# Second graph layer: the kept score blocks serve directly as transposed probabilities

### What is the reference?

```python
h = relu(layernorm(x))
node_att = softmax(h @ node_w, axis=0)          # one weight per node
hh = h @ edge_w
e = hh @ hh.T                                   # symmetric scores, 2048 x 2048
e = where(adj > 0, e, -9e15)
edge_att = softmax(e, axis=1)
out = x + (adj * (node_att * edge_att)) @ (h @ weight) + bias
```

### What was edited?

- A row i now forms only its own blocks j >= i: own span of the mask, own exponential, own transposes by quarter.
- The blocks j > i of row i, masked with the transposed adjacency (`mask_t0`, `mask_t1`, new loads), are written by VectorE to `kept` in an order by column block. Block (j, k) there is already the transpose that row k needs. They are no longer sent through TensorE.
- For row k VectorE subtracts the row maximum from its kept blocks (the maximum is spread along the free axis by one TensorE transpose of a broadcast column), ScalarE applies the exponential and writes `pt_hi`, GpSimd writes `pt_lo`.
- The row maximum of k needs the kept blocks too: VectorE keeps a running maximum over them by column (`first_max`, `col_max`), and one TensorE transpose turns it.
- The row sum comes from two columns of ones behind the support (`s_hi`, width 258). The products are three of 258, 256 and 258 columns, in place of one of 512 and one of 256.
- The node softmax uses two TensorE transposes and VectorE reductions, without GpSimd. The addition of the bias to x on GpSimd no longer stands behind these.

```diff
-                    for j in range(4 * c, min(4 * c + 4, i)):
-                        last = nc.tensor.transpose(ps[:, c, t * P:(t + 1) * P], kept_strip(j, i, i + 1).squeeze(1),
-                                                   ident[:, :])
...
+            def keep_half(i, h):
+                    if h == 1:
+                        last = nc.vector.tensor_tensor(
+                            kept[:, k0 - HALF:, i, :], strips[:, k0 * P:k1 * P].rearrange("p (t n) -> p t n", n=P),
+                            w[:, 0:k1 - k0, :], ALU.add)
+                    else:
+                        for k in range(k0, k1):
+                            last = nc.vector.tensor_tensor(kept_column(k, i, i + 1).squeeze(1),
+                                                           strips[:, k * P:(k + 1) * P], w[:, k - k0, :], ALU.add)
...
+            def column_maxima(j):
+                    nc.vector.tensor_tensor(col_max[:, k0:k1, :], before, kept[:, k0:k1, j, :], ALU.max
+                                            ).then_inc(colmax_ready, 1)
...
+            def kept_minus_max(i, q):
+                j0, j1 = kept_chunk(i, q)
+                w = kept_column(i, j0, j1)
+                dve.wait_ge(mbc_done, i)
+                nc.vector.tensor_tensor(w, w, ps[:, row_bank(i), 0:P].unsqueeze(1).broadcast_to([P, j1 - j0, P]),
+                                        ALU.add).then_inc(sub_ready, 1)
...
+            def kept_exp(i, q):
+                w = kept_column(i, *kept_chunk(i, q))
+                act.wait_ge(sub_ready, chunk_count(i, q))
+                nc.scalar.activation(w, w, ACT.Exp).then_inc(kexp_ready, 1)
+            def kept_hi(i, q):
+                act.wait_ge(kexp_ready, chunk_count(i, q))
+                act.wait_ge(quarter_done, 4 * (i - 1) + q + 1)
+                nc.scalar.copy(pt_hi[:, j0:j1, :], kept_column(i, j0, j1)).then_inc(khi_ready, 1)
...
+                    pool.wait_ge(khi_ready, chunk_count(i, q))
+                    nc.gpsimd.tensor_tensor(pt_lo[:, j0:j1, :], kept_column(i, j0, j1),
+                                            pt_hi[:, j0:j1, :].bitcast(f32), ALU.subtract).then_inc(klo_ready, 1)
...
+                nc.tensor.transpose(ps[:, row_bank(i), 0:P], found, ident[:, :]).then_inc(colt_done, 1)
...
+                nc.tensor.transpose(ps[:, row_bank(i), 0:P], neg_max[:, i % 2:i % 2 + 1].broadcast_to([P, P]),
+                                    ident[:, :]).then_inc(mbc_done, 1)
...
+                if 4 * q < i:
+                    pe.wait_ge(klo_ready, chunk_count(i, q))
+                if 4 * q + 4 > i:
+                    pe.wait_ge(ptlo_ready, own_quarter_count(i, q))
+                    nc.tensor.matmul(o[:, 0:DX], pt_hi[:, j, :], s_hi[:, j, :], start=(j == 0), stop=False)
+                    nc.tensor.matmul(o[:, 0:D], pt_hi[:, j, :], s_lo[:, j, :], start=False, stop=False)
+                    last = nc.tensor.matmul(o[:, 0:DX], pt_lo[:, j, :], s_hi[:, j, :], start=False,
+                                            stop=(j == NT - 1))
...
                 for q in range(4):
                     quarter_products(i, q)
                     if n < NT and q == (1 if n < HALF else 0):
                         spread_maximum(n)
```

More of the change, by code:

```diff
@@ L109, in build_two_graph_blocks @@
             ew = sb("ew", [P, EW, 2, GN], f32, l0)
+        kept = sb("kept", [P, NT - HALF, NT - 1, P])
         hh_hi = sb("hh_hi", [P, KD, N], f32r)
         hh_lo = sb("hh_lo", [P, KD, N], f32r)
[L114 to L118, removed]
+        s_hi = sb("s_hi", [P, NT, DX], f32r)
+        w1_split = ExitStack()
+        with w1_split:
+            w1_hi = sb("w1_hi", [P, KD, 2 * D + 2], f32r, w1_split)
+            w1_lo = sb("w1_lo", [P, KD, 2 * D + 2], f32r, w1_split)
         pt_hi = sb("pt_hi", [P, NT, P], f32r)
         pt_lo = sb("pt_lo", [P, NT, P], f32r)
-        kept_b = sb("kept_b", [P, 11 + 10 + 9 + 8, P])
-        row_max2 = sb("row_max2", [P, 2, 2])
+        s_lo = sb("s_lo", [P, NT, D], f32r)
+        first_max = sb("first_max", [P, P])
+        col_max = sb("col_max", [P, HALF, P])
+        mask = sb("mask", [P, NAT, HALF, P])
+        mask_t0 = sb("mask_t0", [P, HALF - 1, P])
+        mask_t1 = sb("mask_t1", [P, HALF, P])
+        em = sb("em", [P, 2, N])
+        row_max3 = sb("row_max3", [P, 2, 3])
         neg_max = sb("neg_max", [P, 2])
-        row_sum = sb("row_sum", [P, 2])
         row_rsum = sb("row_rsum", [P, 2])
-        row_flag = sb("row_flag", [P, 2])
+        row_flag = sb("row_flag", [P, NT])
         row_coef = sb("row_coef", [P, 2])
-        o_part = sb("o_part", [P, 2, D])
         o_sb = sb("o_sb", [P, 2, D])
@@ L174, in build_two_graph_blocks @@
         s1_done, s1_hi, s1_lo, v_ready = sem("s1_done"), sem("s1_hi"), sem("s1_lo"), sem("v_ready")
-        vmax_s, vgmax_s, vneg_s, vexp_s, vgsum_s, vr_s, natt_ready = (
-            sem("vmax_s"), sem("vgmax_s"), sem("vneg_s"), sem("vexp_s"), sem("vgsum_s"), sem("vr_s"),
+        vmax_s, vspread_s, vneg_s, vexp_s, vgsum_s, vr_s, natt_ready = (
+            sem("vmax_s"), sem("vspread_s"), sem("vneg_s"), sem("vexp_s"), sem("vgsum_s"), sem("vr_s"),
             sem("natt_ready"))
-        mask_loaded = [sem("mask_loaded0"), sem("mask_loaded1")]
+        mask_loaded = [sem(f"mask_loaded{n}") for n in range(NAT)]
+        mask_t_loaded = [sem("mask_t_loaded0"), sem("mask_t_loaded1")]
         mask_ready = sem("mask_ready")
+        mask_t_ready = sem("mask_t_ready")
+        first_ready = sem("first_ready")
+        ones_ready = sem("ones_ready")
+        colmax_ready, colt_done = sem("colmax_ready"), sem("colt_done")
+        mbc_done, sub_ready = sem("mbc_done"), sem("sub_ready")
+        kexp_ready, khi_ready, klo_ready = sem("kexp_ready"), sem("khi_ready"), sem("klo_ready")
+        cmr_ready = sem("cmr_ready")
         kept_ready = sem("kept_ready")
@@ L199, in z_rows, with halves, half_count, own_span @@
             return em[:, n % 2, 0:GT * D].rearrange("p (t d) -> p t d", t=GT)
[L201 to L208, removed]
+        def halves(i):
+            return (0, 1) if i < HALF else (1,)
+        def half_count(i, h):
+            return sum(len(halves(n)) for n in range(i)) + len([g for g in halves(i) if g <= h])
+        def own_span(i, h):
+            return max(i, h * HALF), (h + 1) * HALF
         def kept_span(i, h):
@@ L216, in kept_count, with kept_column, strip_slot, strip_turn @@
             return sum(k0 < k1 for k0, k1 in (kept_span(n, g) for n, g in spans))
+        def kept_column(i, j0, j1):
+            if i >= HALF:
+                return kept[:, i - HALF, j0:j1, :]
+            at = NT - 1 - i
+            return kept[:, HALF - 1 - i, at + j0:at + j1, :]
+        def strip_slot(i, h):
+            return h if i < HALF else i % 2
+        def strip_turn(i, h):
+            strips = [(n, g) for n in range(NT - 1) for g in range(2) if kept_span(n, g)[0] < kept_span(n, g)[1]]
+            return [u for u in strips if strip_slot(*u) == strip_slot(i, h)].index((i, h))
+        def strip_before(i, h):
+            strips = [(n, g) for n in range(NT - 1) for g in range(2) if kept_span(n, g)[0] < kept_span(n, g)[1]]
+            return [u for u in strips if strip_slot(*u) == strip_slot(i, h)][strip_turn(i, h) - 1]
+        def kept_chunk(i, q):
+            return 4 * q, min(4 * q + 4, i)
+        def chunk_count(i, q):
+            return sum((n + 3) // 4 for n in range(i)) + q + 1
+        def own_quarters(i):
+            return range(i // 4, 4)
+        def own_quarter_count(i, q):
+            return sum(len(own_quarters(n)) for n in range(i)) + q - i // 4 + 1
+        def row_bank(i):
+            return 0 if i < HALF else i % 2
         def kview(w):
@@ L252, in _, with load_mask, load_mask_t @@
             sp.wait_ge(x1_kept, NG)
-            for t in range(2):
-                sp.dma_start(mask[:, t, :], adj_v[t]).then_inc(mask_loaded[t], 16)
-            for i in range(NT + 1):
-                if i + 2 < NT:
-                    sp.wait_ge(em_ready, 2 * i + 2)
-                    sp.dma_start(mask[:, i % 2, :], adj_v[i + 2]).then_inc(mask_loaded[i % 2], 16)
+            def load_mask(i, h):
+                m = half_count(i, h) - 1
+                k0, k1 = own_span(i, h)
+                if m >= NAT:
+                    sp.wait_ge(em_ready, m - NAT + 1)
+                sp.dma_start(mask[:, m % NAT, 0:k1 - k0, :],
+                             adj_v[i][:, k0 * P:k1 * P].rearrange("p (t n) -> p t n", n=P)
+                             ).then_inc(mask_loaded[m % NAT], 16)
+            def load_mask_t(i, h):
+                k0, k1 = kept_span(i, h)
+                if k0 < k1:
+                    s = strip_slot(i, h)
+                    if i > 0:
+                        sp.wait_ge(kept_ready, kept_count(*strip_before(i, h)))
+                    sp.dma_start((mask_t0, mask_t1)[s][:, 0:k1 - k0, :],
+                                 adjt_rows[i][:, k0 * P:k1 * P].rearrange("p (t n) -> p t n", n=P)
```

(226 more changed lines are left out.)

174 lines of the change are left out of this document (62 added, 112 removed).

### What did one profiled run look like?

The page is one execution under the profiler, slowest core; times in us unless marked ns, Lnnn a source line. Parts: engine busy times, 40 slices in busy tenths (PEclk is TensorE's granted clock), DMA queues, the critical chain, the costliest instruction groups (busy, mean ns, idle before and its releaser), DMA issues.

```text
span 422.4 us, 7168 instructions
## 1 busy us (share of the span) xinstructions
PE 398.4 (94%) x2832; PEld 371.0 (88%) x2832; DVE 292.1 (69%) x583; ACT 261.8 (62%) x348; POOL 36.2 (9%) x49
## 2 busy tenths in 40 slices
PE   0799999999999999999999896999999999999996
PEld 0699999999999999999889785888888898889985
DVE  3786489998997999796996436354555555555663
ACT  0354598886976878672656663366566666665551
POOL 3130000100010022001020008000000000000000
PEclk9999999999999999999999996999999999999999
DMA  7863024463335142000050222133233333333000
GB/s 232 233 184 99 2 62 140 103 196 99 99 100 157 41 132 66 1 2 2 0 201 0 101 99 64 61 112 113 102 112 113 112 112 113 113 112 111 16 12 25
DMA packets 18362, 39.68 MB, mean 94 GB/s; under 512 B 2592, under 2 KB 7968, under 8 KB 16288
## 3 DMA queue, kind: packets, MB, share of 16 engines
q1 hardware_dynamic: 8800, 22.55, 15.3%
q0 software_dynamic: 8448, 16.78, 13.6%
q10 hardware_dynamic: 1088, 0.00, 0.1%
HBM read 37.23 MB, written 2.10 MB: 93 GB/s over the span
## 4 chain that ended last, share of the span: by engine, by line
PE 85%; issue 6%; DVE 5%; DMA 1%; ACT 1%; POOL 1%; SPq 0%; DVEq 0%; POOLq 0%; ACTq 0%
PE ps L226 18%; PE ps L971 14%; PE ps L869 7%; PE ps L870 7%; PE ps L884 7%; PE ps L886 7%; PE ps L885 7%; PE ps L975 7%; PE ps L958 6%; PE ps L942 3%; DMA w_raw<-in_L_gnn_W_gcnb_dram 1%; PE ps L827 1%; DVE stage_lo L526 1%; POOL x_sb L316 1%; DVE z_sb L636 0%
## 5 line engine op out<-in xcount | busy, mean ns | idle before, releaser
L971 PE MATMUL ps<-s_hl,pt_hi 128*128 128x512 f32 x256 | 94.3, 406 | 0.0
L458 ACT CAST pt_hi<-ps 128x512 fp32r<-128x512 f32 x64 | 34.8, 589 | 66.1 <-PE ps L958 66.1
L884 PE MATMUL ps<-ab_hi,e_hi 128*128 128x258 f32 x256 | 72.4, 283 | 0.0
L885 PE MATMUL ps<-ab_lo,e_hi 128*128 128x256 f32 x256 | 72.1, 282 | 0.0
L886 PE MATMUL ps<-ab_hi,e_lo 128*128 128x258 f32 x256 | 72.1, 281 | 0.0
L975 PE MATMUL ps<-s_hl,pt_lo 128*128 128x256 f32 x256 | 69.9, 283 | 0.0
L870 PE MATMUL ps<-ab_lo,adj_ring 128*128 128x258 f32 x256 | 61.8, 282 | 0.0
L869 PE MATMUL ps<-ab_hi,adj_ring 128*128 128x258 f32 x256 | 61.8, 282 | 0.0
L971 PEld LDWEIGHTS ps<-s_hl,pt_hi 128*128 128x128 f32 x256 | 48.9, 191 | 10.5
L767 DVE SCALAR_TENSOR_TENSOR o_part<-ps,row_coef,x_sb 128x256 f32<-128x256 f32 x16 | 7.7, 484 | 64.2 <-PE ps L971 54.8
L734 DVE CUSTOM_DVE_ANT_0 em<-ps,mask 128x1024 f32<-128x1024 f32 x32 | 39.0, 1219 | 18.5 <-issue 16.8
(11 more groups left out here) (116 smaller groups left out, 725.4 us busy)
## 6 DMA issues: line engine op xcount, KB each, us to landing
adj_ring<-in_adj_t_dram POOLq DMA_DIRECT2D x16, 1024.0 KB, 5.5
mask<-in_adj_dram SPq DMA_DIRECT2D x16, 1024.0 KB, 4.8
x_sb<-in_x_dram SPq DMA_DIRECT2D x4, 512.0 KB, 7.4
out_dram<-o_sb SPq DMA_DIRECT2D x16, 128.0 KB, 1.7
w_raw<-in_L_gnn_W_sa_dram SPq DMA_DIRECT2D x1, 256.0 KB, 4.9
a_bc<-in_L_gnn_a_sa_dram SPq DMA_DIRECT2D x1, 256.0 KB, 5.4
w_raw<-in_L_gnn_W_gcnb_dram SPq DMA_DIRECT2D x1, 256.0 KB, 5.8
w_raw<-in_L_gnn_edge_w_dram SPq DMA_DIRECT2D x1, 256.0 KB, 6.8
```

The costliest lines, as they stand in the source:

```text
L884: nc.tensor.matmul(ps[:, t, 0:DX], hi, ab_hi[:, j, 0, 0:DX], start=(j == 0), stop=False)
L885: nc.tensor.matmul(ps[:, t, 0:D], hi, ab_lo[:, j, 0, 0:D], start=False, stop=False)
L971: return nc.tensor.matmul(ps[:, 6 + i % 2, :], pt_hi[:, j, :], s_hl[:, j, :, :], start=(j == 0), stop=(j == NT - 1))
```

### What were the times without the change?

| engine | busy us | share of the span |
|---|---|---|
| PE (TensorE matmuls) | 398.4 | 94% |
| PEld (weight loads, overlapping) | 371.0 | 88% |
| DVE (VectorE) | 292.1 | 69% |
| ACT (ScalarE) | 261.8 | 62% |
| POOL (GpSimd) | 36.2 | 9% |

### What was expected?

The prediction took TensorE to bound the second layer: 424.4 us, minus 27 for transposes, minus 6.5 for the row 1 stall, plus 9 for new waits, gives about 400 us, range 392 to 411.

### Faster or slower?

Run time went down by 5.5%.

The changed kernel takes 400.96 us (median of 4 runs, 399.97 to 401.8), the kernel before 424.15 us beside it. The ratio is 0.945, with a 95% interval of 0.943 to 0.9469: 23.2 us faster. The profiled execution has a span of 398.6 us.

The account below looks back on a forecast made before the run.

Parts of the forecast that it names:

- TensorE sets the pace, the others wait for it; 208 transposes fewer are worth 27 us: Second layer: TensorE is busy almost without a gap, so 208 fewer transposes save 27 us.
- The size of a transpose: TensorE, second layer: eight transposes take 1.03 us, so each was priced at 0.13 us.
- The products, set at no change: TensorE's products in the second layer: same total width, a pair steps by 0.35 us, so no change in time.
- The stall at row 1: Late GpSimd bias additions idle TensorE 4.0 us, half-clock restart about 2.5 more; starting them earlier saves 6.5 us.
- New waits: TensorE in the second layer's rows: about half a microsecond of new waits per row, 9 us in all.
- The chain from the spread maximum through ScalarE and GpSimd: Per ready chunk, VectorE to GpSimd: 3.1 us against 4.2 us of remaining products and next scores; nearly fits.
- the feared other side: In-order chain falls behind products; TensorE waits some 2.5 us in each of 15 rows, about 428 us; slower 0.06.
- VectorE's work: VectorE, second layer: net plus 15 to 20 us, to 8 or 9 us per row, under TensorE's in most rows.

### Why was the prediction right in the time, and wrong in a step on the way?

The prediction was 400 us, in a range of 392 to 411; the measured time is 400.96 us. The pieces of its sum did not all hold, and part of the agreement is luck.

**"TensorE sets the pace, the others wait for it; 208 transposes fewer are worth 27 us": this step failed as it was argued.** With 208 transposes alone left out of the old kernel (their blocks then hold stale values) the time fell by only 5.0 us, to 419.3. The old row had a second bound right under the first: VectorE, in its program's order, waited for the last product of a row, finished the row, masked the next and split it, before TensorE could go on. That loop takes 9.8 us per row. Before the change TensorE needs 9.8 to 11 us in the rows 7 to 13, so the loop stayed hidden: in the late rows TensorE showed 10.00 us busy of every 10. The prediction didn't name the loop, nor that the change opens it; the saving came out because the change does.

**The main cause of the 23.2 us is a pair: 208 transposes fewer on TensorE, worth 21 to 23 us, and late rows (8 to 15 of 0 to 15) whose products no longer wait for VectorE's chain, so that these steps count.** In the changed kernel the first products of a late row are those of the kept blocks, whose probabilities were made ready during the row before; TensorE has them to do while VectorE masks, takes the maximum and splits the own blocks. With one wait added that makes the kept products of rows 8 to 15 wait for the own blocks, and no other work, the changed kernel took 417.0 us, 16.0 us more, and TensorE stood idle 13.0 us ahead of those products. This takes back about what rows 8 to 15 had gained through the change, 16.0 us. Reordering VectorE in the old kernel shows the same from the other side: 423.9 us with the order alone, 419.3 us with the transposes alone, 409.9 us with both.

**That TensorE binds the changed kernel** was shown: 240 transposes put back into it as dead work cost 26.6 us, all of their time. So the steps saved count in full there, which is why a sum made of TensorE's steps alone came out near the measured time.

**The size of a transpose** was set at 0.13 us, from eight that took 1.03 us. That time includes the end of the last one. From the start of the eight to the start of what follows are 0.79 us (320.98 to 321.77 us), 0.10 each; the dead ones cost 0.111 each. 208 are 21 to 23 us, not 27. The products, set at no change, step by 0.36 us for three where the pair stepped by 0.35: some 1.5 us in 256.

The Trainium skill says of matmul busy time that it is a bad measure of how close a kernel is to its limit, as matmuls are pipelined (Trainium Kernel Development and Optimization, Performance Expectations). The trace agrees: TensorE's share is 94% before and after, while the time fell by 5.5%.

**The stall at row 1**, where the first finished row waited for the bias additions on GpSimd, was put at 6.5 us. With the additions moved early alone, rows 0 and 1 took 25.0 us and not 31.5: 6.4 us. The prediction had not seen that the place of GpSimd's reductions matters elsewhere: in that run they stood last, row 0's first product came 5.0 us later, and only 2.0 us were left. The change drops the reductions, and the first transpose of the program starts at 11.11 us, as before (11.07).

**New waits** were allowed 9 us, half a microsecond per row. TensorE's recorded waits from 225 us on are 6.2 us, where the kernel before had 2.1 us besides the stall, and they are not spread: 3.0 us in the opening, where row 1 waits for the kept blocks of row 0, 1.6 and 0.8 us for low parts, 0.8 us for GpSimd. The chain from the spread maximum through ScalarE and GpSimd keeps up, so the feared other side, 2.5 us in each of 15 rows, did not come. VectorE's work grew by 24 us (292.1 to 316.1), where 15 to 20 were expected.

A sum with the measured sizes: 21 to 23 us of transposes and 6.4 us of the stall, less 4.1 us of waits (6.2 that came, 2.1 that went) and 1.5 us of products, is 22 to 24 us; 23.2 were measured. The prediction's 27 for the transposes is 4 to 6 us too much, and its 9 for all that goes against them 3 us too much. They err in opposite directions, and that they nearly cancel is luck.

What stays open: the kernel before with 208 transposes fewer and VectorE's order changed still needed 9.0 us per row in rows 8 to 14, where the changed kernel needs 7.65. In that run the exponential of a late row begins only when ScalarE has converted a whole row of the mask (1.92 us, from 376.37 us on), and itself takes 2.0 us for the 2048 columns; TensorE's waits end with it or with the low parts. How much of the difference is the overlap and how much the shorter masking and exponential of the own blocks was not separated.

### What carries over to other kernels?

Before you count steps saved on a busy engine as time, look for the longest wait of the other engines inside one round of the loop (here VectorE's 3.5 to 5 us for the last product): if their work after that wait, plus the busy engine's part that must come first, is about as long as the round, the saving ends there. An in-order engine that waits for the result of its own round should get that work one round later, and the busy engine should have something ready from the round before to begin with. Price a pipelined instruction from start to start, not by the busy time of a run of them.

### What did the hardware show that was not expected?

GpSimd's partition reductions take 0.4 us each, but gaps go with them that are far longer. In the kernel before, the bias additions behind them began after 7.95 us of idle time that no recorded wait explains ("issue"). With the reductions behind the additions there were 5.72 us of it ahead of the first reduction, of which 2.1 passed before its operand was ready (at 235.89 us), and 10.46 us at the program's start, where the kernel before has 0.33. The Trainium skill speaks of about 6 us, with no instruction in the profile, for the first call of a freshly loaded GpSimd routine (GPSIMD Engine Reference, Instruction dispatch). The three gaps are of that order; that code loading makes them was not tested.

VectorE's running maximum in the changed kernel, which reads two operands from SBUF, took 1.22 us for 1024 columns in most rows, but 2.23 and 1.95 us in two where GpSimd worked all the while (at 299.67 and 310.68 us). Masking, which reads PSUM and one SBUF operand, took 0.82 us for 640 columns both with GpSimd at work throughout (at 353.0 us) and without it (at 267.4 us). The Trainium skill states that GpSimd shares its SBUF interfaces with VectorE, with contention for VectorE instructions of two SBUF inputs (GPSIMD Engine Reference, Specifications). The trace agrees, and it shows which of the two pays:

```profile
288.29 1.21 DVE L887 TENSOR_TENSOR col_max<-col_max,kept 128x1024 f32<-128x1024 f32 x1
288.52 2.12 POOL L393 TENSOR_TENSOR pt_lo<-kept,pt_hi 128x512 fp32r<-128x512 f32 x1 [10.04 <-ACT pt_hi L565]
```
```profile
299.51 2.70 POOL L393 TENSOR_TENSOR pt_lo<-kept,pt_hi 128x512 fp32r<-128x512 f32 x2 [8.87 <-ACT pt_hi L565]
299.67 2.23 DVE L887 TENSOR_TENSOR col_max<-col_max,kept 128x1024 f32<-128x1024 f32 x1
```

Where VectorE had begun first it kept its 1.21 us, and GpSimd's 512 columns took 2.12 us where they take 1.29 alone. Where GpSimd had begun first, its 512 columns took 1.30 us and VectorE was the longer one.
